# Graph layers on one core: table rows as two scaled float16 parts, one-byte counts as matmul weights

### What is the reference?

```python
h = jnp.maximum(_layernorm(x), 0.0)
# pass 0: norm = deg_inv[from_] * deg_inv[to_]
m_j = norm[:, None] * (x_j + x_j * x_i @ W1_w.T + W1_b)      # x_i = h[from_], x_j = h[to_]
x = x + leaky(segment_sum(m_j, to_))
h = jnp.maximum(_layernorm(x), 0.0)
# passes 1 and 2
agg = segment_sum(h[src], dst);  mean_neigh = agg / maximum(deg, 1.0)[:, None]
h = h @ W_self.T + mean_neigh @ W_neigh.T + b                # relu between the two
x = x + h
```

### What was edited?

The table rows of all three passes become float16 in two parts: the value scaled down by 2 to the 11th, and the scaled rest. In pass 0 the row has 260 columns (129 for each part, a column of ones and padding) in place of 388; in passes 1 and 2 it has 256 columns as before, in half the bytes, 512 for a gathered row. The counts are multiplied as the one-byte values that they are, and the casts on ScalarE and VectorE go. One-hots of the tails are bfloat16 in every pass. The weights of the neighbour products are scaled by powers of two worked out from their norms at the start, and VectorE scales back when it takes the sums: two operations on PSUM instead of a reduction and one operation. The late blocks of counts are stored whole in place of 16-column runs. The rows of a next pass are loaded during the last ticks of the pass before where their place is free. The ring of gathered rows has 4 and 5 places in passes 1 and 2 instead of 3 and 4.

```diff
@@ -25,10 +25,13 @@
 ROW0 = 132
-PARTS = 3
-W0 = PARTS * P + 4
 PAIR = 2 * P
+ONE = P + 1
+W0 = 2 * ONE + 2
 ROWS = PAIR + 2
+HIGH = 2.0 ** 11
+BOTH = 2.0 ** 22
+NORM = 11.5
 EPS = 1e-5
 SLOPE = 0.01
 BANK = 512
@@ -36,11 +39,11 @@
 TAIL_EDGE = 283264
-RING = (5, 3, 4)
-ONES = (5, 3, 3)
+RING = (5, 4, 5)
+ONES = 5
 HOTS = 3
-PIECES = 4
 DEEP = 5
+SUMS = 4
 LAGS = 11
 SIGMA = 5.0
 TAIL_SIGMA = 4.0
@@ -261,11 +256,10 @@
-    parts0 = nc.dram_tensor("parts0", [rows, W0], BF16).ap()
-    parts1 = nc.dram_tensor("parts1", [rows, PAIR], F32).ap()
-    parts2 = nc.dram_tensor("parts2", [rows, PAIR], F32).ap()
-    counts = nc.dram_tensor("counts", [GROUPS, loops, P, 2 * HALF * P], F8).ap()
-    counts_late = nc.dram_tensor("counts_late", [STEPS[1] - GROUPS, LATE_RUNS, P, tiles * LATE_RUN], F8).ap()
+    parts0 = nc.dram_tensor("parts0", [rows, W0], F16).ap()
+    parts1 = nc.dram_tensor("parts1", [rows, PAIR], F16).ap()
+    parts2 = nc.dram_tensor("parts2", [rows, PAIR], F16).ap()
+    counts = nc.dram_tensor("counts", [STEPS[1], loops, P, 2 * HALF * P], F8).ap()
@@ -1079,19 +1032,16 @@
-                casts_of_step(sp, nth, s - 2)
+                sp.wait_ge(s_agg, steps_before[nth] + s - 1)
                 g = dense_at[nth][s]
-                if g < GROUPS:
-                    sp.dma_start(in_runs(k), counts[g].rearrange("c p e -> p c e")).then_inc(s_c[k], 16)
-                else:
-                    for b in range(LATE_BUFS):
-                        sp.wait_ge(s_counts[b], stored_runs(b, (g - GROUPS + 1) * LATE_RUNS))
-                    sp.dma_start(stage_late[k].rearrange("p r t n -> p r (t n)"), counts_late[g - GROUPS].rearrange("r p e -> p r e")).then_inc(s_c[k], 16)
-
-            def store_run(n):
-
-                sp.wait_ge(s_evict, evicts_to[last_of_run[n]])
-                sp.dma_start(counts_late[n // LATE_RUNS, n % LATE_RUNS], run[n % LATE_BUFS].rearrange("p t n -> p (t n)")).then_inc(s_counts[n % LATE_BUFS], 16)
+                if g >= GROUPS:
+                    sp.wait_ge(s_counts[(g - GROUPS) % 2], stored_blocks((g - GROUPS) % 2, g - GROUPS + 1))
+                sp.dma_start(in_runs(stage[k]), counts[g].rearrange("c p e -> p c e")).then_inc(s_c[k], 16)
+
+            def store_late(g):
+
+                sp.wait_ge(s_evict, evicts_of[g])
+                sp.dma_start(counts[g].rearrange("c p e -> p c e"), in_runs(late_stage[(g - GROUPS) % 2])).then_inc(s_counts[(g - GROUPS) % 2], 16)
@@ -1145,23 +1095,17 @@
                 if nth == 2:
-                    products_of(sp, piece_of[1, STEPS[1] - 1, e])
+                    sp.wait_ge(s_agg, steps_before[1])
                 elif e == 0:
-                    sp.wait_ge(s_visit, starts_at[GROUPS])
-                if nth == 1 and len(under[c]):
-                    n = max(first_freed.index(b) for b in under[c])
-                    if n < halves - 1:
-                        sp.wait_ge(s_piece, n + 1)
-                    else:
-                        sp.wait_ge(s_agg, steps_before[1])
-                sp.dma_start(Xr[:, c * HALF:(c + 1) * HALF, 0:PAIR].bitcast(F32),
+                    sp.wait_ge(s_tailrel, 2)
+                sp.dma_start(rows_in[nth][:, c * HALF:(c + 1) * HALF, 0:PAIR],
                              parts_of[nth][c * HALF * P:(c + 1) * HALF * P, :].rearrange("(t p) f -> p t f", p=P)).then_inc(s_xp[c], 16)
...
-                for e in range(halves):
+                for e in ahead_at[nth].get(None, []):
                     load_ahead(nth + 1, e)
@@ -1190,18 +1136,20 @@
...
                             load_next(nth, j)
+                            for e in ahead_at[1].get(j, []) if nth == 1 else []:
+                                load_ahead(2, e)
@@ -1223,29 +1171,29 @@
...
+            act.wait_ge(s_normps, 1)
+            act.activation(norms[:, 4:7], bank(7, 0, 3), ACT.Sqrt)
+            act.activation(norms[:, 7:8], norms[:, 3:4], ACT.Sqrt).then_inc(s_normed, 1)
+            act.wait_ge(s_wscale, 1)
+            for k in range(2):
+                a = act.activation(w_t[:, 2 * k + 1, :], w_t[:, 2 * k + 1, :], ACT.Copy, scale=norms[:, 10 + k:11 + k])
+            a.then_inc(s_wscaled, 1)
...
-                act.activation(Xp[:, n * HALF:(n + 1) * HALF, 0:P], tout[:, k, :, 0:P], ACT.Copy).then_inc(s_tout, 1)
-                if n:
-                    second_part(n - 1)
+                act.activation(Xp[:, n * HALF:(n + 1) * HALF, 0:P], tout[:, k, :, 0:P], ACT.Copy, scale=1.0 / HIGH).then_inc(s_tout, 1)
 
             def lows(k):
@@ -1277,14 +1225,13 @@
...
-                to = stage[k][:, :, a - g * P:b - g * P] if g < GROUPS else run[run_of[q] % LATE_BUFS][:, :, (a - HEAD) % LATE_RUN:(a - HEAD) % LATE_RUN + b - a]
+                to = (stage if g < GROUPS else late_stage)[k][:, :, a - g * P:b - g * P]
@@ -1297,7 +1244,7 @@
-                    act.activation(split_r[:, n % 3, 0:P], bank(7, 0, P), ACT.Copy)
+                    act.activation(split[:, n % 3, 0:P], bank(7, 0, P), ACT.Copy, scale=1.0 / HIGH)
@@ -1397,19 +1344,9 @@
-                def cast_piece(g):
-
-                    to, of = cast(act, g)
-                    act.activation(to, of, ACT.Copy).then_inc(s_castA, 1)
-
-                for g in range(PIECES):
-                    if not by_vector[g]:
-                        cast_piece(g)
                 for j in range(2 * GROUPS - 2, places[0]):
                     tick(0, j)
                 for g in range(len(stream)):
-                    if g >= PIECES and not by_vector[g]:
-                        cast_piece(g)
@@ -1540,12 +1474,10 @@
...
-                    if nth == 2:
-                        for b in range(LATE_BUFS):
-                            pool.wait_ge(s_counts[b], stored_runs(b, late_stores))
                     for n in range(first_sub[nth], n_subs):
@@ -1640,9 +1575,9 @@
...
-                    hots_of, rows_of = (S[:, one, :], ring[:, row, 0:w]) if nth == 0 else (S_r[:, one, :], ring_r[:, row, :])
-                    t = pe.matmul(bank(b, 0, w), hots_of, rows_of, start=first + c == 0, stop=first + c == tail_visits[tail_order[nth][i]] - 1, skip_group_check=True)
+                    one, row = (m % n * CHUNKS + c for n in (ONES, RING[nth]))
+                    rows_of = (ring if nth == 0 else ring_pairs)[:, row, :]
+                    t = pe.matmul(bank(b, 0, w), S[:, one, :], rows_of, start=first + c == 0, stop=first + c == tail_visits[tail_order[nth][i]] - 1, skip_group_check=True)
@@ -1722,26 +1657,16 @@
...
-                if nth and e % HALF == 0:
-                    g = piece_of[nth, s, e // HALF]
-                    if by_vector[g]:
-                        pe.wait_ge(s_castV, casts_to[1][g])
-                    else:
-                        pe.wait_ge(s_castA, casts_to[0][g])
+                            pe.wait_ge(s_const, 5)
                 if nth and s == 0 and e % HALF == 0:
                     pe.wait_ge(s_xp[a // HALF], 16 * nth + 16)
                 w = W0 if nth == 0 else ROWS if s in built_in[nth] else PAIR
-                if nth == 0:
-                    counts_of, rows_of = stage[k][:, a, :], Xp[:, a, 0:w]
-                else:
-                    counts_of, rows_of = cast_r[:, piece_of[nth, s, e // HALF] % PIECES * HALF + e % HALF, :], Xr[:, a, 0:w]
-                m = pe.matmul(bank(b, 0, w), counts_of, rows_of, start=e == 0, stop=e == tiles - 1, skip_group_check=True)
+                m = pe.matmul(bank(b, 0, w), stage[k][:, a, :], rows_in[nth][:, a, 0:w], start=e == 0, stop=e == tiles - 1, skip_group_check=True)
@@ -1863,6 +1789,28 @@
+            def weight_squares():
+
+                dve.wait_ge(s_w, 8 * 16)
+                dve.wait_ge(s_prepared_act, 1)
+                dve.tensor_tensor(squares[:, 0:3, :], w_in[:, 1:4, :], w_in[:, 1:4, :], ALU.mult)
+                own(dve.tensor_tensor(squares[:, 3, :], bias12[:, 0, :], bias12[:, 0, :], ALU.mult))
+                dve.tensor_reduce(norms[:, 0:4], squares, AX.X, ALU.add).then_inc(s_squares, 1)
+
@@ -1894,33 +1842,20 @@
...
-                dve.tensor_tensor(Xp[:, a:b, 2 * P:3 * P], rest[:, n % 2], Xp[:, a:b, P:2 * P], ALU.subtract).then_inc(s_split0, 1)
-
-            def split_table(n):
-                rest_of(n)
-                if n:
-                    third_part(n - 1)
+                if n == 0:
+                    dve.memset(Xp[:, :, 2 * ONE:W0], 1.0)
+                dve.tensor_copy(Xp[:, a:b, P:P + ONE + 1:ONE], dinv_parts[:, a:b, :])
+                dve.scalar_tensor_tensor(Xp[:, a:b, ONE:ONE + P], Xp[:, a:b, 0:P], -HIGH, tout[:, n % 2, :, 0:P], ALU.mult, ALU.add).then_inc(s_split0, 1)
@@ -2040,17 +1980,13 @@
...
-                if nth == 0 and m >= ONES[0]:
-                    dve.wait_ge(s_tail, m - ONES[0] + 1)
-                elif nth:
-                    dve.wait_ge(s_tail, max(m - ONES[1] + 1, subs_before[1]))
-                to = S if nth == 0 else S_r
-                columns_of = iota_l if nth < 2 else iota_p
+                e = m % ONES * CHUNKS
```

(93 more changed lines are left out.)

221 lines of the change are left out of this document (98 added, 123 removed).

### What did one profiled run look like?

One profiled execution on the slowest core, in us unless ns is written; L12 is line 12 of the kernel. 1 busy time (PEld: TensorE's weight loads), 2 busy tenths in 40 slices (PEclk: granted clock), 3 DMA queues, 4 the chain that ended last, 5 costly groups with the idle time before them and its releaser, 6 DMA issues.

```text
span 3584.4 us, 74727 instructions
## 1 busy us (share of the span) xinstructions
PE 3272.9 (91%) x26412; PEld 2796.7 (78%) x26412; DVE 2772.3 (77%) x7631; ACT 2200.0 (61%) x4235; POOL 2543.0 (71%) x2533
## 2 busy tenths in 40 slices
PE   0069999999999999999899999999998999999998
PEld 0045666666666666666799999999998999999998
DVE  6799998988888888887467777777775777777776
ACT  1434566566666666666477777777775555555554
POOL 7717877777767777777377777676774777777775
PEclk9999999999999999999999999999999999999999
DMA  7363354555545555555877777777779777777775
GB/s 202 90 150 102 117 157 148 155 166 167 160 147 166 163 159 159 170 159 165 276 247 248 250 246 252 249 253 241 246 251 307 252 255 249 248 251 254 250 251 182
DMA packets 521514, 731.27 MB, mean 204 GB/s; under 512 B 68718, under 2 KB 459603, under 8 KB 520635
## 3 DMA queue, kind: packets, MB, share of 16 engines
q1 hardware_dynamic: 347010, 406.66, 34.7%
q0 software_dynamic: 116048, 284.86, 26.7%
q10 hardware_dynamic: 58080, 34.88, 3.3%
HBM read 552.54 MB, written 174.54 MB: 203 GB/s over the span
## 4 chain that ended last, share of the span: by engine, by line
PE 70%; POOL 11%; DVE 9%; issue 5%; DMA 3%; ACT 1%; SPq 0%; ACTq 0%; DVEq 0%; POOLq 0%
PE ps L1740 52%; PE ps L1704 8%; PE ps L1645 7%; POOL arena L1510 4%; POOL ring_r L1510 4%; DVE arena L2033 3%; DVE arena L2028 3%; POOL arena L1479 3%; PE ps L1680 2%; DMA ring_r<-parts,arena 2%; DMA table<-arena 1%; PE ps L1658 1%; PE ps L1670 1%; DVE arena L2105 0%; DMA arena<-parts,arena 0%
## 5 line engine op out<-in xcount | busy, mean ns | idle before, releaser
L1510 POOL DMA_INDIRECT ring_r<-parts,arena x1322 | 1305.9, 988 | 547.7 <-issue 373.4
L1740 PE MATMUL ps<-Xr,cast_r 128*128 128x256 f32 (+1 forms) x12544 | 1647.6, 286 | 11.7 <-DMA Xr<-parts 10.7
L1740 PEld LDWEIGHTS ps<-Xr,cast_r 128*128 128x128 f32 x12544 | 1552.5, 190 | 21.1 <-issue 9.7
L1289 ACT ACTIVATE arena<-ps 128x392 fp8e3<-128x392 f32 x2048 | 989.2, 497 | 599.2 <-PE ps L1704 583.6
L1403 ACT ACTIVATE cast_r<-arena 128x896 fp32r<-128x896 fp8e3 x1024 | 957.9, 951 | 593.0 <-PE ps L1740 585.8
L1510 POOL DMA_INDIRECT arena<-parts,arena x984 | 1059.0, 1076 | 318.2 <-issue 295.1
L1740 PE MATMUL ps<-arena 128*128 128x388 bf16 x4900 | 1120.9, 328 | 32.4 <-DVEq L2108 32.4
L1704 PE MATMUL ps<-arena 128*128 128x196 bf16 (+1 forms) x5550 | 1034.0, 239 | 40.5 <-DVE arena L2033 30.9
L1704 PEld LDWEIGHTS ps<-arena 128*128 128x128 bf16 x5550 | 498.7, 100 | 230.4 <-DVE arena L2033 49.8
L2028 DVE TENSOR_TENSOR arena<-arena 128x384 bf16<-128x384 bf16 (+4 forms) x1618 | 563.0, 380 | 134.7 <-PE ps L1704 129.2
L2033 DVE TENSOR_TENSOR arena<-arena 128x588 bf16<-128x588 bf16 (+4 forms) x1618 | 657.9, 438 | 0.0
(11 more groups left out here) (191 smaller groups left out, 1728.6 us busy)
## 6 DMA issues: line engine op xcount, KB each, us to landing
arena<-counts SPq DMA_DIRECT2D x97, 1568.0 KB
counts<-arena SPq DMA_DIRECT2D x50, 1568.0 KB
arena<-counts_late SPq DMA_DIRECT2D x27, 1568.0 KB
Xr<-parts SPq DMA_DIRECT2D x28, 896.0 KB, 12.1
counts_late<-arena SPq DMA_DIRECT2D x112, 196.0 KB
ring_r<-parts,arena POOLq DMA_INDIRECT x1322
arena<-table SPq DMA_DIRECT2D x294, 64.0 KB
arena<-parts,arena POOLq DMA_INDIRECT x984
```

What stands on the lines that cost most here:

```text
L1289: act.activation(to, ps[:, unit_bank(q), 0:(b - a) * tiles].rearrange("p (n a) -> p a n", n=b - a), ACT.Copy, saturate=False).then_inc(s_e ...
L1510: pool.indirect_dma_start(to, None, parts_of[nth], bass.IndirectOffsetOnAxis(ap=tail_idx[:, i, first + c:first + c + 1], axis=0)).then_inc ...
L1740: m = pe.matmul(bank(b, 0, w), counts_of, rows_of, start=e == 0, stop=e == tiles - 1, skip_group_check=True)
```

### How long did it take before?

| what | value |
|---|---|
| time, median of 3 runs (lowest to highest) | 4478.44 us (4473.98 to 4479.86) |
| span of the profiled execution | 3584.4 us |
| TensorE busy | 3272.9 us, 91% |
| VectorE busy | 2772.3 us, 77% |
| ScalarE busy | 2200.0 us, 61% |
| GpSimd busy | 2543.0 us, 71% |
| mean granted TensorE clock | 0.992 |
| DMA | 731.27 MB, mean 204 GB/s |

### What happened to the run time?

New time over old: 0.9845, so faster.

The changed kernel takes 4414.65 us (median of four runs, 4398.81 to 4439.12) beside 4479.15 us for the kernel before in the same job: a ratio of 0.9845, with a 95% interval of 0.9806 to 0.9884. The kernel before took 4410 to 4509 us from job to job, so experiments are compared by their ratios to the kernel before of the same job. Lengths of passes from different jobs carry this difference too, up to some 2%.

A forecast was written before the change was run, and what follows sets the result against it. GpSimd's row gathers, nearly full beside TensorE, were taken as the bound behind it. Gains of 30 us (first pass), 50 (second) and 20 (pass borders and third) sum to 100 us off: 4378 us, range 4290 to 4440.

The forecast's parts named there:

- TensorE's columns fall, but most of it can't be had: TensorE, all passes: near 300 us less in the first pass, near 140 in the others, mostly lost since GpSimd stays full.
- GpSimd is full, at 0.95 us and 0.30 us of issue for each gather: GpSimd's row gathers: nearly a full load beside TensorE before the change, and the bound behind it; issue about 0.30 us each.
- The part of the time outside the span stays: Whole kernel: the measured time not covered by the profile's span was to remain unchanged; the prediction gives no size.
- A gather's cost goes by its instruction, not by its bytes: GpSimd: no shorter gather from smaller rows, as 1024-byte rows took 947 ns and 776-byte rows 1035 ns.
- 30 us in pass 0: First pass: idle time that is not issue (318.2 less 295.1 us) and an earlier start of gathers, together 30 us.
- 50 in pass 1: Second pass: GpSimd waits go and gathers, without VectorE's copies beside them, move from 988 ns toward 947: 50 us.
- 20 in pass 2: Pass borders and third pass: the 13.28 us wait for rows and its like go, little else gained: 20 us.
- 119 ns may fall to about 108: TensorE, passes after the first: time of a product, near 140 us for 12544 and 1322 products.
- The other side: Third-pass one-hots from SBUF and packed VectorE work lengthen gathers by 0.08 us; with weight scaling, 4500 us; chance of slower 0.03.

### Why the forecast came near, and where its reasons failed

The change makes the rows float16 in two parts, takes 128 of 388 columns from each product of the first pass, and drops the casts of the counts. The forecast was 100 us less (4378); measured were 65 us less, 4479.15 to 4414.65, ratio 0.9845 (0.9806 to 0.9884).

**The main cause.** In the timed executions, what TensorE has to do does not set the time of either kernel; gaps in its instructions do, and these come with the 2306 indirect DMAs of GpSimd. Again and again TensorE's instructions come in a trickle, one to three after each idle stretch of about 1 us, and the half clock follows. With one gather where there were up to five, and every TensorE instruction kept, the changed kernel took 3279 us, ratio 0.7407, clock 0.993. Stretches of over 0.7 us in which TensorE starts nothing fell from 941 us to 208; 1804 gathers fewer, 1120 us less. TensorE's saving of columns went into these gaps: in pass 0 its busy time fell by 220 us (1562 to 1341), its idle time rose by 131, and the clock fell from 0.90 to 0.84.

**"TensorE's columns fall, but most of it can't be had": right.** With the columns of pass 0 given back the changed kernel had a ratio to the kernel before of 0.9882 (0.9825 to 0.9939), not to be told from 0.9845. With half of the columns of passes 1 and 2 gone, an estimated 590 us, it had 0.9808 (0.9762 to 0.9855). The forecast priced a column at 0.42 ns and named 46 products of 256 columns in 5.47 us as the source; these give 0.46. Its size for what TensorE saves was still near: without the gaps a product of pass 0 took 328 ns with 388 columns and 275 with 260, where 50 ns less were forecast.

**"GpSimd is full, at 0.95 us and 0.30 us of issue for each gather": wrong for the timed executions.** This was the step that failed. GpSimd was idle 1580 us ahead of its gathers in the changed kernel, 705 of them waiting for TensorE. In pass 2, 661 gathers at 1.25 us would be 826 us; the pass took 1035. GpSimd waits for TensorE, and TensorE, in its gaps, for nothing that the profile shows. With no gather awaited by TensorE, and all of them made, passes 1 and 2 still took 1103 and 1028 us. So the saving was lost, as forecast, but not by the way that the forecast gave: that the time came near is in part luck.

**"The part of the time outside the span stays": there is no such part.** The forecast took 894 us between span (3584) and time (4478) for work outside the span. The kernel before, profiled again, has spans of 4482 to 4526 us, each within 2 us of its time. The first profile shows almost no gaps, 107 us in stretches of over 0.7 us where the repeat has 769; its rows show a regime that none of the timed runs with all gathers was in.

**"A gather's cost goes by its instruction, not by its bytes": right in the main.** Rows of half the size left a gather of pass 2 at 947 ns before and 948 after; in pass 1 it took 1044 and then 984. Gathers of 32 rows instead of 128 took 922 ns in place of 1009 and were no help to the time: where TensorE waits for no gather, the ratio was 0.9795 with whole ones and 1.0114 with these (4538 us).

**The terms.** Forecast: 30 us in pass 0, 50 in pass 1, 20 in pass 2. The two profiles differ by 90, 1 and 25 us (2000 to 1910, 1120 to 1119, 1060 to 1035). They are of different jobs, and their differences add up to 116 us where the medians differ by 65, so each is uncertain by tens of us. The 50 us of pass 1, which were to come from shorter gathers and waits that go, did not show. Gathers there did get 60 ns shorter, but they did not bind.

**The product of 256 columns, "119 ns may fall to about 108": right.** It shows where no gaps are: with few gathers pass 2 took 845 us before and 758 after the change, which for some 6940 matmuls is 122 and 109 ns. The Trainium skill, page "TensorE: Matmul & The Clock Gate", section "Back-to-back issue gap", gives 262 cycles for 256 columns, which at 2.4 GHz is an estimate of 109 ns; the trace agrees.

**The other side.** One-hots read from SBUF were feared to lengthen each gather by 0.08 us. A gather took 997 ns in the changed kernel, and in the kernel before 1043 in pass 0 and 995 in the others: no.

**What stays open.** By which way gathers and gaps hang together. Not by the gathers' bytes, and not by a wait of TensorE. GpSimd's instruction, its packets and its semaphore updates were not told apart. The loading of instructions doesn't look like the way: its main queue has 218 packets of 16 KB where the changed kernel has 674 gaps, and a packet took a median of 1.04 us in the kernel before both with the gaps and with few gathers.

Nor is it shown why the first profile of the kernel before, with all its gathers, had hardly a gap. The recording itself was not the same. The first trace holds 61,511 semaphore updates by DMAs, the repeat of the same program 18,551, so most are missing there. The kernel before with few gathers should have 28,864 fewer than the first (1804 gathers, 16 each), an estimate of 32,650, and holds 29,490. In the changed kernel with few gathers in passes 1 and 2 alone, the updates kept, measured against the DMA packets of at most 8 bytes, are 28% in pass 0, where the gaps are, and 88 and 86% in the others, where none are. So a rival stands: the gaps may come from recording so many events, and the gathers only by adding to these. The executions that were timed after the change have each a span and a granted clock on record, so none of them is known to be free of recording. One finding doesn't bear it out: within the passes of the changed kernel, in slices of 4 us, the missing updates hardly go with the number of matmuls (a correlation of -0.14 to -0.01, where 0 is none). The Trainium skill, page "NOTIFIC — the notification-queue block", section 7.1, tells of a setting in which a full queue of records stalls the engine that writes them. No run here shows whether this is at work.

### What carries over to other kernels?

Compare the profile's span with the measured time before a row is used: here they were 20% apart, the profile was of another regime, and every sum from it inherited that. Where TensorE's idle time is put down to "issue" in the midst of a run without waits, take away work of another engine, and only then narrow its products; here four fifths of the gathers gone brought the ratio from 0.98 to 0.74, where 128 of 388 columns in pass 0, or half of them in passes 1 and 2, moved nothing that could be measured. And a change whose saving is hidden by something else can be priced by removing that something from both kernels: 7.7 to 9.0% here, seen as 1.5%.

### What did the runs show of the hardware?

In the timed executions, gaps in TensorE's instructions came with the indirect DMAs of GpSimd. Each one taken away gave back 0.62 us in the mean of the changed kernel, from 0.42 to 0.81 by pass, and 0.50 in the kernel before (4499 to 3605 us in one job). The gaps stayed where TensorE waited for no gather (4330 us), and where each then moved 32 rows in place of 128 (4538 us). This is no rule for every execution: one trace of the kernel before, with all 2306 of them, has a span of 3584 us and hardly a gap, and it is not settled whether the recording of the executions makes the gaps.

Less work for TensorE at the same number of gathers lowered its granted clock and not the time: in pass 2 the clock was 0.91 with 256 columns, 0.77 with 128, and 1.00 with few gathers; in pass 0 it was 0.91 with 388 columns and 0.84 with 260.
